# Expert weights folded by a broadcast transfer and GpSimd subtractions, and second-pass causal zeros by GpSimd selects, in a decoder layer on one core

## The diff under test

- **Fold.** `WM`, `WG`, `cWM`, `cWG`, `bs` and the matrix `fold` go. SP loads row 127 of each expert's weights a second time, broadcast over 128 partitions (`bw0` to `bw7`, 256 KB each, ahead of `w0` to `w7`), and the gate's row (`bg`). Four of these go to a new tile `last_row`, four into rooms that are used only later (`gT` and `gated`). GpSimd subtracts it from rows 0 to 126 of the weights in place (`ws0` to `ws7`, 512 columns each; `wg`, 8 columns). `bb` waits for the loads, and the first `F` for all eight subtractions and for `bb`.
- **Causal zeros of the second pass.** `mask_k` and its matmuls go. After the exponential of a B unit, GpSimd sets the entries of the diagonal blocks above the diagonal to zero by a select, in place in `probs` (`zB`, 12 jobs): 1024 columns for a unit of a first tile, 512 for one of a second. `PB` waits for this select instead of for the exponential. The masks of the first pass stay.
- **Table.** All five orders are new. Three splits of maxima (`sC000`, `sC011`, `sC101`) go from GpSimd to VectorE and one (`sC010`) the other way; some restacks and copies change between ScalarE and VectorE. There are 28 `N` jobs with 55 matmuls.

```diff
 "pe":
-        ... UB000:t2 TC010:w0 N1:y JKB1:w0 UB001:t1 SC015:t2 SB013:t0 JQC1:w0 SB010:t1 UC010:t2 PB000 PB001 UC011:t0
-        OU10:w0 GT01:t2 GT00:t1 OU01:t2 OU00:t1 N5:y GT11:t0 N2:y OU11:t0""",
+        ... UA02:t1 VC0:w0 UA03:t0 UA04:t1 N1:y UA05:t2 PA000 PA001 UA06:t1 UA07:t2 RKC00:t0 TA10:w0 N2:y RKC01:t1 PA010 PA011
+        JQC1:t0 SC015:t2 PC003 TC010:w0 UB000:t0 UB001:t1 SC016:t2 JQB1:w0 SC014:t0 RQC10:t1 RQC11:t2 PB000 UC010:t0 SC106:t2
+        SC103:t1 PC011 ZX00:w0 SC101:t2 UC016:t1 UC017:t0 PC012 SC102:t2 WX00:w0 SC105:t1 UB010:t0 PC013 UB011:t2 UB012:t1
+        UB013:t0 PB010 TC101:w0 SC116:t2 PB011 SC113:t1 TC100:w0 RKB10:t0 RKB11:t2 PB012 SC112:t1 PB013 SC110:t2 XX00:w0
+        ... SC111:t2 PC103 UB100:t0 UB101:t1
+        YC10:w0 TC111:t2 SB112:t0 TC110:w0 SB110:t2 SB111:t1 PB100 XX01:w0 SB113:t0 PB101 GL01:w0 F010:t2 F011:t2 UC110:t0
+        PC112 F012:t2 F013:t2 UB110:t1 UB111:t0 PC113 UB112:t1 UB113:t2 XX10:w0 F014:t0 F015:t0 GL10:w0 F016:t2 F017:t2 PB110
+        F111:t0 F112:t2 F113:t2 F114:t1 F115:t1 GT00:t0 F116:t2 F117:t2 OU00:t1 N11:y GT11:t2 N2:y OU11:w0""",
 "dve":
-        aD116 oX00 oX01 oX10 lO00 oX11 lO10 lO01 lO11""",
+        f116 aD114 aD116 oX10 oX00 oX11 lO10 lO00 lO11""",
 "pool":
-        ib ov xr om sA00 bs ob sA01 sA10 rA0 xA0 sA11 sC000 sC001 rA1 xA1 sB01 sC011 sC100 sC101 sB11 sC110 rX01 sC111 rX00 gp01
-        rX10 gp00 gp10 rX11 gp11 rO00 rO01 rO10 rO11""",
+        ib ob ov xr om wg sA00 ws0 ws1 sA01 ws4 ws2 ws6 ws3 ws7 sA10 ws5 rA0 sA11 xA0 sC001 sB01 rA1 xA1 sC010 zB000 zB001 sC100
+        zB010 zB011 rX00 zB012 zB013 gp00 rX01 sC111 sC110 zB100 zB101 sB11 gp01 rX10 zB110 zB111 zB112 zB113 gp10 rO01 rX11
+        gp11 rO10 rO00 rO11""",
 "sp":
-        w0 w1 w2 w3 w4 w5 w6 w7 mA00 mA01 mA10 mA11 mC000 mC001 mB00 mC010 mC011 mB01 mC100 mC101 mB10 mB11 bb mC110 mC111 st00
+        bg bw0 bw1 bw2 bw3 bw4 bw5 bw6 bw7 w0 w1 w2 w3 w4 w5 w6 w7 mA00 mA01 mA10 mA11 mC001 bb mC000 mB01 mB00 mC010 mC011
 ...
 UB:
-                    for i in range(2):
-                        diag = o[:, i * 512:(i + 1) * 512].rearrange("p (m k) -> p m k", k=keys)[:, :, q * P:keys]
-                        last = nc.tensor.matmul(diag, ident_bf[:], mask_k[:, 0:len(pairs), :], start=False, stop=True)
 PB:
-                    wait_emptied(pe, ("UB", b, q, n))
+                    pe.wait_ge(s_zeroed, nth[("zB", b, q, n)])
 F:
+                        pe.wait_ge(s_less, E)
 gpsimd:
+                elif kind == "ws":
+                    pool.wait_ge(ld_w1[b], 32)
+                    G.tensor_tensor(w1T[0:P - 1, b, :], w1T[0:P - 1, b, :], row_room(b)[0:P - 1], ALU.subtract).then_inc(s_less, 1)
+                elif kind == "zB":
+                    _, b, q, n = job
+                    wait_emptied(pool, ("UB", b, q, n))
+                    keys = (q + 1) * P
+                    diag = probs[:, unit_of[("EB", b, q, n)] % NPT, :].rearrange("p (m k) -> p m k", k=keys)[:, :, q * P:keys]
+                    G.affine_select(out=diag, in_=diag, compare_op=ALU.is_ge, fill=0.0, base=0,
+                                    pattern=[[0, 1024 // keys], [1, P]], channel_multiplier=-1).then_inc(s_zeroed, 1)
 sync:
+                elif kind == "bw":
+                    sp.dma_start(row_room(b),
+                                 packs["w1T"][P - 1, b * 2 * HF:(b + 1) * 2 * HF].partition_broadcast(P)).then_inc(ld_w1[b], 16)
                 elif kind == "bb":
                     for e in range(E):
-                        wait_emptied(sp, ("WM", e))
+                        sp.wait_ge(ld_w1[e], 32)
```

More of the change, by code:

```diff
@@ L39 @@
     "pe": """
[L40 to L43, removed]
@@ L48 @@
[L48 to L51, removed]
@@ L52 @@
[L52 to L60, removed]
@@ new lines @@
+        VC1:w0 SA02:t2 SA03:t1 N1:y KC0:w0 SA01:t0 SA04:t1 DKC01 SA07:t2 N1:y SA06:t0 DKC02 TA00:t1 N1:y SA05:t0 RKA1:w0
+        RKC10:t1 N1:y RKC11:t2 KC1:w0 SA14:t0 SA12:t2 UA00:t1 DKC11 UA01:t0 TA01:t1 SA11:t2 SA13:t1 DKC12 SA10:t2 SA16:t0
+        UA02:t1 VC0:w0 UA03:t0 UA04:t1 N1:y UA05:t2 PA000 PA001 UA06:t1 UA07:t2 RKC00:t0 TA10:w0 N2:y RKC01:t1 PA010 PA011
+        UA10:t0 UA11:t1 YA00:w0 YA01:t2 UA12:t0 N1:w0 UA13:t1 ZA0:w0 SA17:t2 SA15:t0 WA0:w0 PA100 PA101 RKC30:t2 RKC31:t1 N1:w0
+        RKC20:t0 N2:w0 XA0:w0 RKC21:t2 JV0:w0 JQC0:t1 N1:y TA11:t0 JKB0:t2 JQB0:w0 N5:y RQC00:t2 RQC01:t1 UA14:t0 N2:w0 SC005:t1
@@ L565, in _ @@
                                 c0 = i * 512 + m * keys + kt * P
[L566 removed]
+                                last = nc.tensor.matmul(o[:, c0:c0 + P], k_stack_b[half(i, KROW), p, q0 + kt * P:q0 + (kt + 1) * P],
                                                  q_stack["B"][half(i, KROW), p, q0 + q * P:q0 + (q + 1) * P],
[L568 to L571 removed]
+                                                 start=(m == 0 and kt == 0), stop=(m == len(pairs) - 1 and kt == q))
                     give(last, job)
@@ L688, in _ @@
                     give(nc.tensor.transpose(o[:, 0:P], x2[:, 2 * b + q, :], ident[:]), job)
-                elif kind in ("WM", "WG"):
-                    if once("fold"):
-                        pe.wait_ge(s_fold, 1)
-                    if kind == "WG":
-                        if once("rest"):
-                            pe.wait_ge(ld_rest, 16)
-                        source = w_gT
-                    else:
-                        pe.wait_ge(ld_w1[b], 16)
-                        source = w1T[:, b, :]
-                    o = take(slot, job)
-                    give(nc.tensor.matmul(o[:, 0:E if kind == "WG" else 2 * HF], fold[:], source, start=True, stop=True), job)
                 elif kind == "GL":
                     _, b, q = job
-                    if once("WG"):
-                        wait_emptied(pe, ("WG",))
+                    if once("gate"):
+                        pe.wait_ge(s_gate_w, 1)
                     o = take(slot, job)
@@ L710, in _ @@
                     _, b, q, e = job
+                    if once("biases"):
+                        pe.wait_ge(s_b1, 16)
                     if once("experts"):
-                        pe.wait_ge(s_b1, 16)
+                        pe.wait_ge(s_less, E)
                     if once(("x2T", b, q)):
@@ L1090, in _ @@
                 elif kind == "om":
-                    for t in (mask_q, mask_k):
-                        ins = G.memset(t[:], 0.0)
-                    link(ins)
+                    link(G.memset(mask_q[:], 0.0))
                     for n in range(4):
-                        G.affine_select(out=mask_q[:, n, :], in_=mask_q[:, n, :], compare_op=ALU.is_ge, fill=NEG, base=0,
-                                        pattern=[[-1, P]], channel_multiplier=1)
-                        ins = G.affine_select(out=mask_k[:, n, :], in_=mask_k[:, n, :], compare_op=ALU.is_ge, fill=NEG, base=0,
-                                              pattern=[[1, P]], channel_multiplier=-1)
+                        ins = G.affine_select(out=mask_q[:, n, :], in_=mask_q[:, n, :], compare_op=ALU.is_ge, fill=NEG, base=0,
+                                              pattern=[[-1, P]], channel_multiplier=1)
                     ins.then_inc(s_mask, 1)
```

90 lines of the change are left out of this document (46 added, 44 removed).

## The program it belongs to

```python
x = layernorm(x + attn(x))      # 16 query heads, one key/value head, no mask
x = layernorm(x + xattn(x, c))  # causal self-attention + cross-attention over 512 context rows, summed, then Wp
x = layernorm(x + ffn(x))       # 8 experts, top 2 of a softmax gate

att = jnp.where(causal, q @ k.T * scale, -inf); y = softmax(att) @ v      # part B
attc = qc @ kc.T * scale;                       y = y + softmax(attc) @ vc  # part C
for e in range(8):
    a, b = jnp.split(x @ W1[e].T + b1[e], 2, axis=-1)     # 256 + 256 columns
    out = out + ((a * sigmoid(b)) @ Wo.T + bo) * comb[..., e:e + 1]
```

## Baseline

| | us |
|---|---|
| median of 3 runs | 189.94 (189.91 to 191.33) |
| profiled execution | 191.22 |
| its span, first to last instruction | 189.5 |
| mean granted TensorE clock | 0.985 of full |

### One profiled run, no edit

How to read it: one execution, slowest core, us unless ns; L and a number is a source line. 1 busy time by engine, 2 the same in 40 slices (tenths; PEclk the granted TensorE clock), 3 DMA queues, 4 the chain that set the end, 5 groups by cost and what they waited for, 6 DMA issues and landing times.

```text
span 189.5 us, 5111 instructions
## 1 busy us (share of the span) xinstructions
PE 172.8 (91%) x2037; PEld 93.1 (49%) x2048; DVE 148.8 (79%) x324; ACT 114.7 (61%) x169; POOL 40.6 (21%) x147
## 2 busy tenths in 40 slices
PE   7998897999999989999699999999999999999970
PEld 3654352445342366645445654665667744444440
DVE  7489961697598769998959989959867459989994
ACT  3743299693949688568557671876589633442510
POOL 7165300014000113002100110103343440003224
PEclk9999999999999999999969999999999999999997
DMA  5990000000000000000000000000000000000001
GB/s 141 303 383 24 4 3 0 6 0 3 4 0 0 4 2 3 6 1 3 3 4 3 2 5 5 0 9 7 1 6 3 3 0 0 0 2 0 0 0 55
DMA packets 2984, 4.75 MB, mean 25 GB/s; under 512 B 753, under 2 KB 1489, under 8 KB 2961
## 3 DMA queue, kind: packets, MB, share of 16 engines
q1 hardware_dynamic: 2962, 4.44, 7.1%
HBM read 4.02 MB, written 0.26 MB: 23 GB/s over the span
## 4 chain that ended last, share of the span: by engine, by line
PE 68%; DVE 16%; ACT 9%; issue 4%; POOL 2%; POOLq 0%; DVEq 0%; ACTq 0%
PE t L718 14%; PE y L630 7%; ACT probs L1007 6%; DVE mneg L825 5%; PE t L376 5%; PE w L700 4%; PE t L532 4%; PE t L580 4%; PE y L595 3%; PE y L613 2%; PE t L571 2%; DVE mneg L838 2%; PE t L521 2%; PE t L566 2%; PE t L517 1%
## 5 line engine op out<-in xcount | busy, mean ns | idle before, releaser
L1007 ACT ACTIVATE probs<-t 128x1024 f32<-128x1024 f32 x60 | 58.6, 1028 | 7.5 <-PE t L580 3.3
L838 DVE TENSOR_REDUCE mneg<-t 128x2 f32<-128x1024 f32 x32 | 38.1, 1220 | 6.0 <-PE t L532 5.7
L718 PE MATMUL t<-w1T,x1T 128*128 128x512 f32 x64 | 29.2, 597 | 0.0
L1054 ACT ACTIVATE part_c<-t 128x512 f32<-128x512 f32 x16 | 9.6, 597 | 19.0 <-PE t L718 19.0
L825 DVE TENSOR_REDUCE mneg<-t 128x4 f32<-128x1024 f32 x16 | 18.9, 1217 | 2.5 <-PE t L499 2.4
L1126 POOL CAST mpart<-mneg 128x8 bf16<-128x8 f32 (+1 forms) x13 | 2.7, 208 | 81.4 <-DVE mneg L838 53.2
L630 PE MATMUL y<-probs,v_c 128*32 128x128 f32 x512 | 17.3, 276 | 0.0
L718 PEld LDWEIGHTS t<-w1T,x1T 128*128 128x128 f32 x64 | 11.5, 190 | 11.7 <-issue 11.4
L630 PEld LDWEIGHTS y<-probs,v_c 128*32 128x32 f32 x512 | 13.0, 109 | 2.5 <-issue 1.7
L832 DVE TENSOR_REDUCE mneg<-t 128x4 f32<-128x1024 f32 (+1 forms) x12 | 14.0, 1207 | 0.0
L1012 ACT ACTIVATE y_sb<-y 128x512 f32<-128x512 f32 x12 | 7.2, 602 | 8.7 <-PE y L613 5.4
(11 more groups left out here) (256 smaller groups left out, 300.7 us busy)
## 6 DMA issues: line engine op xcount, KB each, us to landing
w1T<-in_w1T SPq DMA_DIRECT2D x8, 256.0 KB, 8.0
rest<-in_rest SPq DMA_DIRECT2D x1, 772.0 KB, 7.7
bias_row<-in_rows SPq DMA_DIRECT2D x1, 384.0 KB, 6.4
ctx_room<-in_ctx SPq DMA_DIRECT2D x1, 320.0 KB, 5.7
first<-in_first SPq DMA_DIRECT2D x1, 262.5 KB, 2.8
q_stack_C<-mrow_C SPq DMA_DIRECT2D x16, 3.0 KB
out<-rest SPq DMA_DIRECT2D x4, 64.0 KB, 1.6
first<-in_first SPq DMA_DIRECT2D x1, 128.0 KB, 2.7
```

Source lines behind the costliest of these rows:

```text
L718: last = nc.tensor.matmul(o, x2T[:, (2 * b + q) * P:(2 * b + q + 1) * P], w1T[:, e, :], start=True, stop=True)
L838: emptied(V.tensor_reduce(out=dst, in_=o[:].rearrange("p (i k) -> p i k", i=2), axis=AX.X, op=ALU.max, negate=True), ("SC", b, q, p))
L1007: emptied(A.activation(probs[:, n % NPT, :], o[:], ACT.Exp, scale=SCALE), src)
L1054: A.activation(tanh_b[:, n % NTANH], o[:, :, HF:2 * HF], ACT.Tanh, scale=0.5).then_inc(s_tanh, 1)
```

## Timing with the edit

Run time went down by 3.0%.

| | before | after |
|---|---|---|
| median, us | 189.95 | 184.65 |
| profiled execution | 191.22 | 184.59 |
| its span | 189.5 | 182.8 |
| mean granted TensorE clock | 0.985 | 0.998 |

The ratio is 0.970, with a 95% interval of 0.9645 to 0.9754: faster by 5.3 us between the medians, inside the forecast range, but 2.4 us short of the 7.7 that were forecast.

What follows compares the result with a forecast made beforehand. TensorE, busy 91% of the span, was taken as the bound. Gains and charges, 11.7 - 4.0 - 1.0 + 0.5 = 7.2, with a third of the old clock fall 7.7, gave 182.2 us; range 178.0 to 188.5.

Steps and rivals of the forecast that it cites:

- old clock fall: Low TensorE clock at 94.5 to 98.5 us, priced 1.7 us; a third not coming back lifts the gain to 7.7.
- tail: Behind the last experts, VectorE does two output sums before the last tile's instead of three: 0.5 us gained.
- Taken off TensorE: Eight fold jobs, 6.9 us, and the second pass's key-mask matmuls, 4.8 us, leave TensorE: 11.7 us.
- Fillers: On TensorE, 17 new filler matmuls ahead of the last expert pair, charged 4.0 us for the waits they fill.
- Subtractions: On GpSimd, eight of 512 columns at 1.26 us each, 10.1 us; split sA10 0.4 us late, covered by exponentials.
- Selects: On GpSimd, 1.2 us for 1024 columns and 0.7 for 512; TensorE's waits for all twelve put at 1.0 us.
- upper bound of 5 us: Waits for the twelve selects ahead of PB jobs, with every select at its longest estimated duration: about 5 us.
- What a select shares with VectorE: Selects and VectorE can hold each other up, 0.25 us per meeting, within the 1.0 us; at worst 10.4 us.
- Transfers: SP's 2.1 MB more ahead of the weights take 5.5 us, hidden; first shift transfer up to 1 us late.
- A: Rival: freed time returns as waits, selects 4 us more and sA10 late, 1 showing: 187.2 us, chance 0.15.
- B: Rival: nothing that counts, TensorE's freed time becomes idle because VectorE sets the pace: 189.9 us, chance 0.10.
- C: Rival: slower, TensorE idles more and its clock falls, 1.7 us each; six falls give 192.4 us, chance 0.11.

Runs made afterwards that it cites:

- the fold alone: Kernel before, its old order kept, with only the fold moved to transfers and GpSimd subtractions, key mask still matmuls: 192.67 us, ratio 1.0175.
- both edits: Kernel before with fold and key-mask changes, its old order otherwise kept, new jobs at the nearest free places: 194.71 us, ratio 1.0239.
- the two kernels with fillers: Old order, both edits, filler matmuls where the fold jobs stood: 192.28 us; the same with two GpSimd splits ahead of selects: 192.99 us.

## Afterwards

### Why the prediction was right, and where it was off

The direction held, and so did its reason: TensorE's chain got shorter because a transfer and an idle GpSimd took work over. The forecast gain of 7.7 falls short by 2.4, which goes by steps:

| step | forecast | measured | |
|---|---|---|---|
| body, without the clock term | 11.7 - 4.0 - 1.0 = 6.7 | 5.1 | -1.6 |
| old clock fall | 0.5 | 0, not in the median | -0.5 |
| start | 0 | -1.0 | -1.0 |
| tail | 0.5 | 1.3 | +0.8 |
| sum | 7.7 | 5.4 | -2.3 |

**Taken off TensorE.** The size was not too high: the lines of the folds and of the key mask had 10.1 and 5.1 us of the body's busy time before (over 1 of it by the low clock at 96 us), and both are gone. What failed is that it counts in full wherever it stands on the chain. The masks gave 3.3 of their 4.8. The folds gave nothing in the old order, where the clock fell besides (what they would give there at a full clock was not measured by itself), and 9 us of fillers in their places gained 2.4: they had stood in waits that the chain view doesn't show, because TensorE was busy when those ended. The rows at 56 to 60 us show this for one fold and VectorE; for the others I infer it. In the new order the fold was not measured by itself.

**Fillers.** I charged 4.0 as a measure of the waits they fill, for 17 new matmuls. The count was wrong: by the two tables the body goes from 9 to 32, which is 23 more, since six fewer stand ahead of the first `UA` job (10 instead of 16) besides the six more behind the last expert pair. 23 at my own 0.26 would have been 6.0. They occupy 8.1 us more by the recorded rows (7 of the 9 of before, all 32 of after), 0.32 each, since many stand alone and then take 0.38, not the 0.26 of four in a row. But as a price it was the wrong kind of term, too: nine of them are free, and without any the kernel is slower. The true term is the waits in which they stand. What it came to, with the waits left empty, can be read from the table above: fillers and idle time together rose by 7.9 us, where I had 5.0 for fillers and selects. Against 13.0 us of work instead of 11.7, this is the body's shortfall: 13.0 - 7.9 = 5.1.

**Subtractions.** 1.26 to 1.28 us against 1.26. The line through two rows held over a factor of four. No subtraction waited for a transfer, and sA10 was not late through them.

**Selects.** About 1.10 us for 1024 columns (1.14 in the mean of four) and 0.63 for seven of the eight of 512, against 1.2 and 0.7; TensorE waited 0.5 us for them, against 1.0. GpSimd is busy 56.5 us against about 58. The upper bound of 5 us was not idle: in the old table TensorE's idle time rose by 4.1 us with the selects.

**What a select shares with VectorE.** The maxima took 1221 ns each, as before (1220), and the expert sums 498 instead of 484: little in all. But two meetings can be seen. GpSimd's queue, and VectorE's beside it:

```profile
102.46 0.63 POOL L1111 TENSOR_SCALAR_AFFINE_SELECT probs<-probs 128x512 f32<-128x512 f32 x1
102.59 0.52 DVE L841 CAST mpart<-mneg 128x8 bf16<-128x8 f32 x1
...
141.65 1.26 DVE L947 SCALAR_TENSOR_TENSOR ctx_room<-gated,gate_comb,ctx_room 128x256 f32<-128x256 f32 x2
141.81 1.60 POOL L1111 TENSOR_SCALAR_AFFINE_SELECT probs<-probs 128x512 f32<-128x512 f32 x2 [2.63 <-ACT probs L1001]
```

The cast takes 0.17 us elsewhere; here it takes 0.52 and ends with the select, at 103.1. Two sums take 1.00 to 1.01 elsewhere and 1.26 here, and two selects 1.23 elsewhere and 1.60 here. That is 0.6 us of VectorE and 0.4 of GpSimd. The Trainium skill (SBUF — State Buffer, Who interferes with whom) states an exclusion for a VectorE instruction with two SBUF inputs beside a GpSimd one that reads SBUF. The meeting at 141.65 agrees with it in kind, and so does GpSimd's scaling of 128 columns, 0.88 us once, beside such sums, and 0.62 to 0.64 otherwise; the worst case of 10.4 us that its rule allowed didn't come, as most of what VectorE does beside the selects is maxima, which read PSUM.

**Transfers.** Right: hidden. **Start.** Not foreseen: the first split begins at 18.36 us instead of 17.48, the first shift transfer at 21.86 instead of 20.48, and the first exponential 1.0 later. I had looked at what is queued on SP and GpSimd, and not at TensorE's new order of the projections. The two are separated by the runs in the old table: with the same 5.5 us of transfers and all eight subtractions, but the old order of every engine, the first split begins at 17.41 to 17.55 us and the first exponential at 24.2 or 24.3 (the fold alone, both edits, and the two kernels with fillers). So the transfers cost nothing there, and the 1.0 us belongs to the new table; which of its jobs it is was not tried. GpSimd's queue with both edits in the old table:

```profile
17.43 0.20 POOL L1128 CAST mpart<-mneg 128x16 bf16<-128x16 f32 x1 [3.06 <-DVE mneg L833]
```

**Tail.** The mechanism was right and the size too small. VectorE's queue of the kernel after, behind the last experts:

```profile
176.71 0.28 DVE L955 TENSOR_TENSOR z<-w,xpb 128x128 f32<-128x128 f32 x1
...
177.45 0.27 DVE L955 TENSOR_TENSOR z<-t,xpb 128x128 f32<-128x128 f32 x1
...
178.70 0.29 DVE L955 TENSOR_TENSOR z<-w,xpb 128x128 f32<-128x128 f32 x1 [0.43 <-PE w L730]
```

Three output sums stand there instead of four, the last waiting for its projection, as forecast; it begins 2.0 us behind the first, where it was 2.4 (182.67 to 185.11).

**Clock.** Two errors of mine in one term. The fall of the profiled execution costs 1.3 us by the two levels of the kernel's executions, not the 1.7 worked out from the earlier trace rows. And as I subtracted 1.28 to come to the median, the fall was out already; its third could not be gained again.

**The rivals.** A had the right kind of loss in the wrong place: waits ate some gain, but for VectorE, ScalarE and TensorE's order, not for selects. B was right in part: with half of the cross-attention maxima's columns gone, 1.5 us more come off. C did not come about; without the fillers it would have taken 3.0 us of the gain in the new table, though not passed the time of before, and in the old table, where at least 2.4 us of the loss is the clock's, the time of both edits did pass it.

**The table.** The costliest thing that I had not asked is what the edits would do without it. In this kernel they lose 4.8 us (ratio 1.0239), and with it they gain 5.3. The other half of the question stays open: no run has the new order with folds and masks both still on TensorE, so how much of the 5.3 us a new order alone would give is not shown.

### What to carry to other kernels

A job on the chain of waits may still be filling a wait: look at what is due at its end on the next engine (here VectorE, busy 3.6 of 4 us with the fold and 3.8 without) before its whole length is counted as gain, and expect to have to rewrite the order of the queues to collect it. When work is taken off TensorE, look at the clock in the stretch behind the hole; cheap filler matmuls in the waits, and only where the clock falls, keep it. Work that moves to an idle engine costs little for its duration and more for its place in that engine's queue (here single waits of 0.9 to 1.1 us): ask of each job what stands behind it while it waits. And count fillers by the stretch that they stand in, in both kernels, before they are charged.
